# GpSimd's products of gates and weights wait for sets of maxima, layer by layer

### What does this kernel compute?

```python
x = x + g_msa * o                    # block 0: o = attention(...) @ proj_w.T + proj_b
x = x + g_mlp * ff                   #          ff = (silu(h2 @ w1.T) * (h2 @ w3.T)) @ w2.T
x = x + gt_a * _attention(xm, ...)   # block 1, causal, with bproj
x = x + gt_m * (h @ W2 + b2)
x = x + g1 * _gqa_attn(h, ...)       # block 2, 4 heads of k and v
x = x + g2 * _mlp(h, ...)
x = x + gate_msa * ssm_out           # block 3, no attention
x = x + gate_mlp * ff_out
```

### Which lines change?

Each call of `gated` waits for one more set of maxima than the call before it: gated 0 for the second set, gated 1 for the third, gated 2 for the fourth, gated 3 for the fifth. The order of the instructions of every engine stays as it is, as do the copies of q into its layout by DMA.

```diff
             def gated(l):
 
                 pool.wait_ge(gates_ready, l // 2 + 1)
-                if l == 0:
-
-                    pool.wait_ge(nmax_ready, 1)
+
+                pool.wait_ge(nmax_ready, l + 2)
                 pool.wait_ge(ld_w[l], 16 * W_LOADS[l])
                 pool.wait_ge(ld_row, 16)
                 last = pool.tensor_tensor(wout[l][:, :], wout[l][:, :], gates[:, l, 0, :], ALU.mult)
```

### What did one profiled run look like?

One profiled execution on the slowest core, in us unless ns is written; L12 is line 12 of the kernel. 1 busy time (PEld: TensorE's weight loads), 2 busy tenths in 40 slices (PEclk: granted clock), 3 DMA queues, 4 the chain that ended last, 5 costly groups with the idle time before them and its releaser, 6 DMA issues.

```text
span 230.5 us, 6118 instructions; the slowest of 8 cores (228.3 to 230.5 us)
## 1 busy us (share of the span) xinstructions
PE 195.1 (85%) x2386; PEld 132.0 (57%) x2388; DVE 148.3 (64%) x394; ACT 137.7 (60%) x286; POOL 47.3 (21%) x97
## 2 busy tenths in 40 slices
PE   0678998979998999798799899998977889897764
PEld 0578643545655666475586667665746665344643
DVE  4789759998997883554759796784446449801231
ACT  7474663875875757655354576779874561486242
POOL 6564003950001003000023022240331200000121
PEclk9995699997999999999769999999999999999999
DMA  3899421000000000000000000000000000000000
GB/s 66 107 383 292 143 63 37 5 1 3 4 4 1 4 4 5 0 0 3 1 4 1 4 0 6 4 4 0 4 3 0 0 3 0 1 5 3 0 1 11
DMA packets 7326, 6.78 MB, mean 29 GB/s; under 512 B 1837, under 2 KB 6274, under 8 KB 7298
## 3 DMA queue, kind: packets, MB, share of 16 engines
q1 hardware_dynamic: 7298, 6.40, 10.2%
HBM read 5.67 MB, written 0.07 MB: 25 GB/s over the span
## 4 chain that ended last, share of the span: by engine, by line
PE 58%; DVE 22%; ACT 8%; issue 5%; DMA 3%; POOL 1%; SPq 1%; DVEq 0%; ACTq 0%
PE o_acc L1181 11%; DVE nmax L929 10%; PE st L1161 7%; PE spare L1301 7%; PE smax L1132 7%; PE spare L1348 4%; PE st L1221 3%; PE spare L1312 3%; PE spare L1114 2%; PE spare L1228 2%; ACT probs L714 2%; PE spare L1248 2%; DMA qx<-max_rows 2%; DMA wada<-in_wada 2%; PE spare L1263 2%
## 5 line engine op out<-in xcount | busy, mean ns | idle before, releaser
L929 DVE TENSOR_REDUCE nmax<-smax 128x1 f32<-128x512 f32 (+3 forms) x144 | 78.1, 594 | 13.1 <-PE smax L1137 6.7
L714 ACT ACTIVATE probs<-st 128x512 f32<-128x512 f32 x120 | 65.0, 593 | 15.9 <-PE st L1161 11.0
L1132 PE MATMUL smax<-kx,qx 64*128 64x512 bf16 (+3 forms) x144 | 39.7, 360 | 4.3 <-DVE nmax L929 3.8
L1181 PE MATMUL o_acc<-probs,vx 128*9 128x128 f32 x960 | 38.6, 278 | 0.4 <-POOL probs L690 0.4
L1161 PE MATMUL st<-qx,kx 64*128 64x128 bf16 x416 | 32.0, 221 | 1.1 <-ACT probs L714 0.7
L661 POOL TENSOR_TENSOR rstd<-ve,minus_half 128x1 f32<-128x1 f32 (+1 forms) x17 | 10.4, 611 | 109.1 <-DVE ve L897 78.1
L1181 PEld LDWEIGHTS o_acc<-probs,vx 128*9 128x9 f32 x960 | 19.9, 90 | 9.7 <-issue 2.6
L1161 PEld LDWEIGHTS st<-qx,kx 64*128 64x128 bf16 x416 | 20.7, 95 | 7.8 <-ACT probs L714 4.4
L1132 PEld LDWEIGHTS smax<-kx,qx 64*128 64x128 bf16 x144 | 11.9, 94 | 20.8 <-DVE nmax L929 10.3
L760 ACT ACTIVATE kx<-spare,edge 128x512 bf16<-128x512 f32 (+1 forms) x19 | 12.6, 664 | 13.3 <-PE spare L1301 12.5
L1221 PE MATMUL st<-lay_k,ident 128*128 128x256 bf16 x126 | 19.2, 273 | 0.5 <-ACT probs L714 0.5
(11 more groups left out here) (139 smaller groups left out, 286.8 us busy)
## 6 DMA issues: line engine op xcount, KB each, us to landing
wada<-in_wada SPq DMA_DIRECT2D x3, 384.0 KB, 10.9
row<-in_row_vecs SPq DMA_DIRECT2D x1, 896.0 KB, 9.6
wqkv<-in_wqkv SPq DMA_DIRECT2D x3, 192.0 KB, 8.9
qx<-parts SPq DMA_DIRECT2D x12, 48.0 KB
wup<-in_wup SPq DMA_DIRECT2D x2, 256.0 KB, 6.2
wdown<-in_wdown SPq DMA_DIRECT2D x2, 256.0 KB, 7.6
wup<-in_wup SPq DMA_DIRECT2D x1, 341.0 KB
qx<-max_rows SPq DMA_DIRECT2D x18, 4.0 KB
```

Source lines behind the costliest of these rows:

```text
L714: nc.scalar.activation(probs[:, v % PROB_SLOTS, :], st[v % ST_BANKS][:, :], ACT.Exp, scale=SCALE).then_inc(exp_done, 1)
L929: nc.vector.tensor_reduce(nmax[:, n % NMAX_SLOTS, c:c + 1], smax[i % MAX_BANKS][:, 0:max_keys(j)], AX.X, ALU.max, negate=True).then_inc(sm ...
L1132: last = mm(smax[i % MAX_BANKS][:, 0:n], qx[l % 2][rows_, h % PLACES, q_slice(j)], kx[l % 2][rows_, k_place(l, h), 0:n], start=True, stop= ...
L1181: last = mm(o_acc[VW * r:VW * r + HD + 1, 128 * g:128 * g + 128], vx[l % 2][:, H * kt + R * g + r, :], probs[:, v % PROB_SLOTS, 128 * r:12 ...
```

### How long did it take before?

| | us |
|---|---|
| median of 3 runs (lowest, highest) | 233.11 (232.76, 242.53) |
| the profiled execution's own time | 232.26 |
| its span on the slowest core (4) | 230.5 |
| spans of cores 0 to 7 | 229.0, 228.6, 228.3, 229.0, 230.5, 230.4, 230.2, 229.5 |
| busy in the span: PE, DVE, ACT, POOL | 195.1, 148.3, 137.7, 47.3 |

### What happened to the run time?

The kernel now needs 0.63% less time.

The kernel takes 231.57 us (median of 5 runs, 230.86 to 231.73) where the one before took 232.76 us (median of 5, 232.47 to 242.53; 3 of its 5 runs are the ones shown ahead of the prediction). The ratio is 0.9937, with a 95% interval of 0.9909 to 0.9964: 0.4 to 0.9% faster, 1.2 us by the medians and 1.5 us by the ratio. One of the five runs of before fell in a disturbed state of the chip and is left out of the ratio. The profiled execution took 230.86 us; its slowest core is core 2 with a span of 229.1 us.

What follows compares the result with a forecast made beforehand. The prediction took VectorE and TensorE together to bound this stretch, with GpSimd off the path. Of 1.5 us gained on VectorE, most should last: 233.1 - 1.4 = 231.7 us, range 230.4 to 233.2.

Steps and rivals of the forecast that it cites:

- GpSimd harmed the path at one place only: Third set of maxima: its closing subtraction took 1.68 us against 0.17 in the second, ending with GpSimd's last product.
- the forecast's reading: At the third set's closing subtraction: VectorE is held off while GpSimd runs tensor products without a gap, 1.68 us.
- 1.5 us on VectorE: Third set's closing subtraction: no longer meeting a GpSimd product, it goes from 1.68 to 0.17 us.
- TensorE's 1.1 us of waiting: TensorE had nothing to do for 1.11 us because of the held subtraction; at least this would be gained.
- the lower clock behind the hold: Shortly after TensorE's wait: 16 products took 1.04 us instead of 0.62; may go, a few tenths on two cores.
- The forecast's rival: Division of the first job's output, beside layer 2's products: held off too, losing 1.5 us; with low clock 233.7 us.

### Why was the prediction right?

**What bound the stretch.** The forecast said that VectorE's maxima and TensorE bound it together, and that GpSimd harmed the path at one place only: the small subtraction that closes the third set of maxima took 1.68 us in place of 0.17, and ended when GpSimd's last product did. That holds, and it is the main cause of the gain: the kernel is faster because this one subtraction is no longer held. On all eight cores that subtraction took 1.43 to 1.73 us before, ended 0.01 to 0.03 us behind GpSimd's last product, and takes 0.17 us after. With only the fourth of GpSimd's four calls held behind the third set, and the other three left where they were, the kernel took 0.9928 of the time before (0.9902 to 0.9954); with all four moved it took 0.9937 (0.9909 to 0.9964). So three of the four new waits bring nothing that can be measured; only the fourth call's five products, those of layer 3, had to move.

**Why VectorE was held.** The forecast read it as VectorE being held off while GpSimd runs tensor products without a gap. The direction is right, the condition is too wide. When the subtraction of two operands from SBUF was replaced by a reduction of one operand, with the products running at the same moment, it took 0.16 us and the kernel 0.9884 of the time (0.9844 to 0.9924). That replacement changed the operation along with the number of operands. A second case keeps two operands: the fold, VectorE's division of the first job's output. Its reciprocal reads PSUM alone, its product reads one operand from PSUM and one from SBUF, and they kept their 0.25 and 0.29 us beside layer 2's products. So in this kernel VectorE was held where it read two operands from SBUF while GpSimd ran instructions that read SBUF; a GpSimd instruction that only writes was not put beside it. The Trainium skill, "SBUF — State Buffer", section "Who interferes with whom", has that rule: a VectorE instruction with two SBUF inputs contends with a GpSimd instruction that reads SBUF, and one with at most one SBUF input, outside some fast modes, does not. The traces agree: 1.68 us against 0.16 us for the two kinds.

**How long it is held.** Here the forecast's reading was wrong in general though right in the one place. When all four calls ran without a gap from 42.4 to 53.4 us, the third subtraction fell among layer 1's products, 5 us behind the start of the row, and took 0.35 us: it waited for the end of one product of about 0.42 us and went in, although GpSimd went straight on. In the kernel before, the second subtraction, also amid layer 1's products, waited at most 0.3 us. Beside layer 3's products the third one was passed over at three boundaries between instructions on core 4, and on all cores its hold lasted some three or four products. The moment at which it starts does not tell them apart: on the eight cores it came from 0 to 0.3 us behind the start of a product, and in the run with the 0.35 us some 0.13 us behind one. What makes layer 3's products different, their own operands or their being the last ones, behind which GpSimd rests, was not settled; the two kernels that would tell (the last two layers exchanged, and more products behind layer 3's) were not run. The Trainium skill, "SBUF — State Buffer", section "SBUF: two separate sides", says that of the two engines the one that starts first has the shared ports for its whole instruction, and the other blocks. The 0.35 us agree with that, the 1.43 to 1.73 us are several instructions long, and the measurement decides here.

**The sum.** Forecast were 1.5 us on VectorE, of which at least TensorE's 1.1 us of waiting would be kept, 1.4 us in all and 231.7 us; measured were 231.57 us, and 1.2 us (medians) to 1.5 us (ratio) less than before. From the second subtraction to the fourth, the six cores at the full clock took 12.59 to 12.89 us before and 11.55 or 11.56 us after: 1.03 to 1.34 us less, where the hold had been 1.26 to 1.55 us beyond the usual 0.17. So the 1.4 us were a little more than any of these six cores lost. The difference is in VectorE's idle time. Ahead of the maxima that follow it waits 0.79 us after and 0.33 us before, and before it waits another 0.27 us two maxima later; VectorE's timeline of the kernel before, core 0:

```profile
46.54 1.71 DVE L942 TENSOR_TENSOR nmax_parts<-nmax,nmax_parts 128x8 bf16<-128x8 f32 x1
...
49.78 1.29 DVE L929 TENSOR_REDUCE nmax<-smax 128x1 f32<-128x512 f32 x2 [0.33 <-PE smax L1132]
51.34 2.48 DVE L929 TENSOR_REDUCE nmax<-smax 128x1 f32<-128x512 f32 x4 [0.27 <-PE smax L1132]
```

Short holds came out of this idle time whole: with one of 0.18 us (all four calls behind the second set) and with one of 0.26 us (one core with only the fourth call held) the stretch still took 11.55 us. Of the long hold the idle time took back only 0.1 to 0.2 us in all, because TensorE, whose scores VectorE waits for, had itself waited for the same subtraction. Over all cores of the runs compared, the span was 229.4 us before (24 runs) and 227.9 us with only the fourth call held (10 runs): 1.5 us less in the mean, more than the six cores' 1.03 to 1.34.

**The clock.** The forecast let the lower clock behind the hold go too, a few tenths on two cores. On cores 4 and 5 of the kernel before, TensorE worked up to the hold, had nothing to do for 1.11 us (core 4), and its clock fell to half (1.2 in place of 2.4 GHz) between 51 and 55 us; those cores took 13.68 and 13.85 us for the stretch, 0.8 to 1.0 us more than cores 0 and 7, which had a hold of the same length and kept the full clock. Core 0 was granted 1.00 from 51 to 55 us. TensorE's windows of core 4 (from:to, length, PE busy, granted clock, DMA share, GB/s):

```profile
51.00:53.00 2.00, 2.00 (x30) 0.61 0.04 10
53.00:55.00 2.00, 2.00 (x28) 0.53 0.00 0
```

In the profiles of the five kernels without the long hold, one core of 40 shows a slower stretch, with a clock of 0.51 to 0.59 from 40 to 48 us, ahead of where the hold would be. The runs without a timeline point the same way: a core's mean clock over its span was 0.956 or less in 68 of 192 cases before (24 runs of 8 cores) and in 28 of 312 without the long hold (39 runs). That makes a link likely, but those runs do not tell in which stretch the clock was low, and the cause of the fall is not shown. Another stretch, between 108 and 121 us, is in both kernels: every core has a clock of 0.50 there, for 2 us on some and 9 us on others. From the fourth subtraction to the sixteenth the cores with the shortest such stretch took 101.2 or 101.3 us, those with the longest 103.2. Single runs of the kernel after still differ by 0.9 us; whether through this is not shown.

**What could have turned it.** The forecast's rival had the fold, beside which layer 2's products now run, held for 1.5 us in turn. The fold did run beside them, and was not held. Leaving all products out left the stretch from the second to the fourth subtraction at 11.54 to 11.56 us, and the kernel at 0.9948 of the time before (0.9919 to 0.9977), no better than with them: their new places are free.

### What carries over to other kernels?

Look for short VectorE instructions whose duration in one place is a multiple of their median, and see what GpSimd does at that moment: here an instruction of 0.17 us took up to 1.73 us in one place. Either move GpSimd's work to where VectorE reads from PSUM or reads one operand (maxima, the fold), or give VectorE's instruction one SBUF operand. Do not count a hold in full where idle time follows it, but do not subtract that idle time either: with 0.79 us of idle time behind it, holds of 0.18 and 0.26 us cost nothing here, and those of 1.26 to 1.55 us cost 1.03 to 1.34, as the engine that VectorE waits for was held up with it.

### What did the runs show of the hardware that was not expected?

A subtraction on VectorE with two SBUF operands, issued into an unbroken row of GpSimd products of 0.42 us, got in at the next boundary between products beside layer 1's (0.35 or 0.36 us on eight cores, 0.17 to 0.49 us for the second set in the kernel before), but beside layer 3's it was held over several boundaries until the row ended (1.43 to 1.73 us on eight cores). Which of the two happens was the same on all eight cores of the one profiled execution of each kernel; what decides it is open.
